# A vision layer: alpha columns in PSUM, and weight maxima spread by TensorE instead of GpSimd

**Profile.** How to read it: one execution, slowest core, us unless ns; L and a number is a source line. 1 busy time by engine, 2 the same in 40 slices (tenths; PEclk the granted TensorE clock), 3 DMA queues, 4 the chain that set the end, 5 groups by cost and what they waited for, 6 DMA issues and landing times.

```text
span 1509.1 us, 39860 instructions
## 1 busy us (share of the span) xinstructions
PE 1286.4 (85%) x15482; PEld 870.5 (58%) x15482; DVE 1054.9 (70%) x1734; ACT 719.1 (48%) x2794; POOL 219.4 (15%) x442
## 2 busy tenths in 40 slices
PE   2367723689999999999999999999999999999975
PEld 2245623566666666666666666666666666666632
DVE  6779946667777777777777777777777777777642
ACT  3142326455555555555555555555555555555520
POOL 2366600011111111111111111111111111111000
PEclk9978866799999999999999999999999999999988
DMA  5148833145555555555555555555555555555431
GB/s 193 41 110 211 209 98 101 27 85 106 106 107 106 106 106 106 106 106 106 106 106 106 106 106 106 106 106 106 106 106 106 106 106 106 106 106 108 94 80 49
DMA packets 339131, 161.25 MB, mean 107 GB/s; under 512 B 303504, under 2 KB 322064, under 8 KB 338976
## 3 DMA queue, kind: packets, MB, share of 16 engines
q1 hardware_dynamic: 338976, 158.84, 50.0%
HBM read 49.75 MB, written 33.55 MB: 55 GB/s over the span
## 4 chain that ended last, share of the span: by engine, by line
DVE 23%; PE 20%; ACT 18%; DMA 12%; SPq 12%; issue 10%; POOL 4%; DVEq 0%; POOLq 0%; ACTq 0%
ACT arena L760 14%; DMA arena<-arena 12%; PE ps L524 10%; PE ps L511 8%; SPq L413 8%; DVE arena L1130 4%; DVE arena L1139 2%; DVE arena L982 2%; DVE stage L1182 2%; POOL arena L827 2%; POOL arena L825 2%; DVE arena L1175 2%; SPq L390 1%; ACT stage L776 1%; SPq L364 1%
## 5 line engine op out<-in xcount | busy, mean ns | idle before, releaser
L524 PE MATMUL ps<-arena,wqkv_s 128*128 128x128 f16 x6144 | 360.2, 221 | 0.0
L760 ACT ACTIVATE arena<-arena 128x64 f32<-128x64 f32 x1024 | 339.8, 333 | 39.7 <-DVE arena L1139 39.7
L524 PEld LDWEIGHTS ps<-arena,wqkv_s 128*128 128x128 f16 x6144 | 354.3, 99 | 0.6
L511 PE MATMUL ps<-wo_s,arena 128*128 128x512 f16 x1536 | 336.7, 379 | 1.9 <-DVE arena L1042 1.9
L511 PEld LDWEIGHTS ps<-wo_s,arena 128*128 128x128 f16 x1536 | 150.2, 98 | 183.1 <-issue 2.1
L511 PE MATMUL ps<-wb_s,arena 128*128 128x512 f16 x768 | 173.0, 382 | 29.2 <-DMA arena<-arena 29.2
L847 POOL TENSOR_SCALAR arena<-arena 128x1 f32<-128x1 f32 x64 | 37.5, 587 | 1075.8 <-DVE arena L1216 897.7
L760 ACT ACTIVATION_READ_ACCUMULATOR arena<-arena 128x1 f32 x1024 | 191.4, 187 | 0.0
L511 PE MATMUL ps<-wa_s,arena 128*128 128x512 f16 x768 | 178.6, 383 | 0.0
L694 ACT ACTIVATE arena<-ps 128x512 f16<-128x512 f32 x128 | 76.4, 597 | 212.4 <-PE ps L524 185.2
L1042 DVE TENSOR_TENSOR arena<-ps,arena 128x512 f16<-128x512 f32 x128 | 85.2, 686 | 115.4 <-ACT arena L694 115.3
(11 more groups left out here) (152 smaller groups left out, 1454.7 us busy)
## 6 DMA issues: line engine op xcount, KB each, us to landing
arena<-h_rows SPq DMA_DIRECT2D x64, 512.0 KB, 4.4
h_rows<-arena SPq DMA_DIRECT2D x64, 256.0 KB, 4.2
out_rows<-arena SPq DMA_DIRECT2D x32, 512.0 KB, 3.5
stage<-in_L_attn_Wqkv SPq DMA_DIRECT2D x1, 4352.0 KB, 13.5
stage<-in_L_attn_Wo SPq DMA_DIRECT2D x8, 512.0 KB, 5.8
arena<-in_x SPq DMA_DIRECT2D x16, 128.0 KB, 4.4
wb_s<-in_L_ffn_A_w SPq DMA_DIRECT2D x1, 2048.0 KB, 18.5
stage<-in_L_ffn_B_w SPq DMA_DIRECT2D x1, 2048.0 KB, 8.2
```

What stands on the lines that cost most here:

```text
L511: mm = pe.matmul(dst, xt[:, s, k, :], w[:, ws, k, cols], start=(k == 0 and n == 0), stop=(k == ktiles - 1 and n == 2))
L524: mm = pe.matmul(bank[BANK_OF[user]][:, (m % 4) * P:(m % 4 + 1) * P], wqkv_s[:, ws, k, m * P:(m + 1) * P], x1T[:, s, k, :], start=(k == 0 ...
L760: ins = act.activation(v, v, ACT.Exp, bias=nmax[:, h:h + 1], accum_out=ssum[:, h:h + 1])
```

**Old kernel.**

| what | value |
| --- | --- |
| time, median of 3 runs | 1509.45 us (1508.36 to 1509.58) |
| the profiled execution: its own time, its span | 1510.9 us, 1509.1 us |
| busy: TensorE, VectorE, ScalarE, GpSimd | 85%, 70%, 48%, 15% |
| first r product of chunk 0 (L982) starts | 53.29 us |
| last contraction (L464, x16) starts, and its length | 184.35 us, 5.30 us |
| the two halves of the Wqkv maximum (L943, L1001) | 4.68 and 4.67 us |
| the split of one eighth of Wqkv on VectorE (L1012) | 1.40 us |
| GpSimd idle before the second maximum of all partitions (L799 at 73.40 us) | 6.06 us |
| "issue" in the chain of waits from 204.02 us, ahead of the first rstd (L847) | 7.31 us |
| DMA: a chunk of h, an eighth of Wo, a chunk of x | 1.05, 0.52 and 0.13 MB |

**Computes.**

```python
A = jnp.exp(A_abslog + 1j * A_phase)          # (64 h, 64 n)
dtA = jnp.log(A)
Cc = (x[..., 0] + 1j * x[..., 1]) * (A - 1.0) / dtA
K = jnp.exp(dtA[:, :, None] * jnp.arange(1024.))
h = 2.0 * jnp.einsum('chn,hnl->chl', Cc, K).real     # (64 c, 64 h, 1024 l)
...
h = h + attention(layernorm(h)) @ Wo     # 32 heads of 32, one k and v head, alibi, causal over 64 rows
z = layernorm(h) @ A_w.T                 # 64 experts of rank 8, gated by the top 16 of a router
h = h + (z * gate) @ B_w.T * 2
```

**Patch.** The exponent's product for the tables goes from GpSimd to VectorE. The part alpha of the tables is written to four PSUM banks (4 to 7), the rest stays in SBUF; the r products read alpha from PSUM. The contractions of a chunk go to two banks (2 and 3) in turn instead of four. The router's product leaves its bank by a ScalarE copy into `router`. The maximum of Wqkv is taken in one reduction before the chunks. `partition_all_reduce` and GpSimd's `scale_of_all` are gone: TensorE multiplies the column of maxima, broadcast, with the identity (`spread_max`), and VectorE reduces the result in PSUM. The product for h and its stores in runs of 1 KB stay.

```diff
         bank = {name: ps[:, n, :] for n, name in enumerate(BANKS)}
+        k_bank = [ps[:, 2 + e, :] for e in range(2)]
+        alpha = [ps[:, 4 + 2 * v:6 + 2 * v, :].rearrange("p b (h k) -> p (b h) k", k=NA) for v in range(2)]
...
+            def spread_max(w, to):
+
+                pe.wait_ge(wmax, w + 1)
+                pe.matmul(to, scales[:, w, 0:1].broadcast_to([P, P]), eye, start=True, stop=True).then_inc(wmax_spread, 1)
+
...
                 for h in range(HC):
-                    wait(pe, krow_ready, HC * (n - 1) + h + 1)
+                    wait(pe, krow_ready, HC * n + h - 1)
                     for q in range(2):
-                        mm = pe.matmul(ps[:, 4 + h, q * RW_:(q + 1) * RW_],
+                        mm = pe.matmul(k_bank[h % 2][:, q * RW_:(q + 1) * RW_],
                                        d_full[b][:, h * DW_ + q * P:h * DW_ + (q + 1) * P],
                 chunk_turn(b, 0, b)
+            spread_max(RW, ps[:, 2, 0:P])
+            pe.wait_ge(router_out, 1)
+            spread_max(QW, ps[:, 3, 0:P])
+            pe.wait_ge(wscale, QW + 1)
             chunk_contract(0, 0)
...
             pe.wait_ge(krow_ready, SEQ)
+            spread_max(AW, bank["sc3"][:, 0:P])
...
                     fill("kv", i, product(bank["small"][:, 0:2 * DH], x1T, wqkv_s, KT, slice(HID, QKV)))
+                    if isinstance(i, int) and i == 0:
+                        spread_max(OW, bank["sc3"][:, 0:P])
+                    if preparing:
+                        take_bank(pe, "s_3", i)
+                        spread_max(BW, bank["sc3"][:, 0:P])
                     take_bank(pe, "q_0", i)
...
                     product_part(bank["wide0"], x2T, wa_s, KT, slice(0, BOT), 0, 2)
+                if isinstance(i, int) and i == 0:
+                    pe.wait_ge(wscale, OW + 1)
                 if on("attn"):
...
             act.activation(keysT_s[:, :], ps[0:RDIM, 2, 0:NE], cp).then_inc(keys_Ts, 1)
+            act.wait_ge(router_filled, 1)
+            act.activation(router, ps[:, 3, :], cp).then_inc(router_out, 1)
             act.wait_ge(exponent_ready, 1)
...
             act.wait_ge(wscale, RW + 1)
-            act.activation(wr_s[:, 0, :, :].rearrange("p k e -> p (k e)"), ps[:, 3, :], cp,
+            act.activation(wr_s[:, 0, :, :].rearrange("p k e -> p (k e)"), router, cp,
                            scale=scales[:, RW, 4:5]).then_inc(router_hi, 1)
                     act.wait_ge(k_stored[b], 64 * j)
-                for h in range(HC):
-                    wait(act, k_ready, HC * n + h + 1)
-                    act.activation(krow[b][:, h * HALF:(h + 1) * HALF], ps[:, 4 + h, :], cp).then_inc(krow_ready, 1)
+                for u in range(HC):
+                    wait(act, k_ready, HC * n + u + 1)
+                    act.activation(krow[b][:, u * HALF:(u + 1) * HALF], k_bank[u % 2], cp).then_inc(krow_ready, 1)
...
             pool.memset(quarter[:, 1:2], -math.pi / 2).then_inc(quarter_set, 1)
-            pool.wait_ge(poles_copied, 2)
-            pool.wait_ge(tab_in, 16)
-            pool.tensor_tensor(etab, aT.unsqueeze(2).broadcast_to([P, SEQ, TK]),
-                               times[:, 0, :].unsqueeze(1).broadcast_to([P, SEQ, TK]),
-                               ALU.mult).then_inc(exponent_ready, 1)
-
-            def scale_of_all(w):
-
-                pool.wait_ge(wmax, w + 1)
-                pool.partition_all_reduce(scales[:, w, 1:2], scales[:, w, 0:1], P, RMAX).then_inc(wmax_all, 1)
-
...
                 chunk(b, b)
-            scale_of_all(QW)
             with pool.Fori(1, CHUNKS // 2) as j:
                     chunk(2 * j + b, b)
-            scale_of_all(AW)
             phase1_over(pool)
...
             dve.wait_ge(poles_copied, 2)
+            dve.wait_ge(tab_in, 16)
+            dve.tensor_tensor(etab, aT.unsqueeze(2).broadcast_to([P, SEQ, TK]),
+                              times[:, 0, :].unsqueeze(1).broadcast_to([P, SEQ, TK]),
+                              ALU.mult).then_inc(exponent_ready, 1)
             wrap(phT, phT, g4[:, 3, :])
...
-            def weight_scale(w):
-
-                dve.wait_ge(wmax_all, w + 1)
+            def weight_scale(w, spread):
+
+                dve.wait_ge(wmax_spread, w + 1)
+                link(dve.tensor_reduce(scales[:, w, 1:2], spread, AX, ALU.max))
                 link(dve.tensor_scalar(scales[:, w, 1:2], scales[:, w, 1:2], 1e-30, None, ALU.max))
...
-            dve.wait_ge(wqkv_in, 16)
-            wqkv_cut = KT // 2 * QKV
-            dve.tensor_reduce(scales[:, QW, 1:2], stage[:, 0:wqkv_cut], AX, ALU.max, apply_absolute_value=True)
-            dve.wait_ge(router_filled, 1)
-            weight_max(RW, ps[:, 3, :])
+            dve.wait_ge(router_out, 1)
+            weight_max(RW, router)
...
+            dve.wait_ge(wqkv_in, 16)
+            weight_max(QW, stage[:, :])
+
             dve.wait_ge(pole_read, 2)
-            link(dve.tensor_tensor(vtab[0], vtab[0], etab, ALU.mult))
-            weight_scale(RW)
-            link(dve.tensor_tensor(vtab[1], vtab[1], etab, ALU.mult))
+            rest = slice(NA, TK)
+            for v in range(2):
+                dve.tensor_tensor(alpha[v], vtab[v][:, :, A_COLS], etab[:, :, A_COLS], ALU.mult)
+                link(dve.tensor_tensor(vtab[v][:, :, rest], vtab[v][:, :, rest], etab[:, :, rest], ALU.mult))
+            weight_scale(RW, ps[:, 2, 0:P])
+            weight_scale(QW, ps[:, 3, 0:P])
...
-            dve.wait_ge(router_hi, 1)
-            dve.scalar_tensor_tensor(wr_s[:, 1, :, :].rearrange("p k e -> p (k e)"), ps[:, 3, :], scales[:, RW, 4:5],
-                                     wr_s[:, 0, :, :].rearrange("p k e -> p (k e)"),
-                                     ALU.mult, ALU.subtract).then_inc(router_lo, 1)
-
                 def r_product(dst, v):
-                    alpha = vtab[v][:, hs, A_COLS].unsqueeze(3).broadcast_to([P, HC, NA, NB])
-                    beta = vtab[v][:, hs, B_COLS].unsqueeze(2).broadcast_to([P, HC, NA, NB])
-                    return dve.tensor_tensor(dst.rearrange("p (h a b) -> p h a b", h=HC, a=NA), alpha, beta, ALU.mult)
+                    a = alpha[v][:, hs, :].unsqueeze(3).broadcast_to([P, HC, NA, NB])
+                    b = vtab[v][:, hs, B_COLS].unsqueeze(2).broadcast_to([P, HC, NA, NB])
+                    return dve.tensor_tensor(dst.rearrange("p (h a b) -> p h a b", h=HC, a=NA), a, b, ALU.mult)
...
                 chunk(b, b)
-            link(dve.tensor_reduce(scales[:, QW, 2:3], stage[:, wqkv_cut:KT * QKV], AX, ALU.max,
-                                   apply_absolute_value=True))
-            dve.tensor_tensor(scales[:, QW, 0:1], scales[:, QW, 1:2], scales[:, QW, 2:3], ALU.max).then_inc(wmax, 1)
+            dve.wait_ge(router_hi, 1)
+            dve.scalar_tensor_tensor(wr_s[:, 1, :, :].rearrange("p k e -> p (k e)"), router, scales[:, RW, 4:5],
+                                     wr_s[:, 0, :, :].rearrange("p k e -> p (k e)"),
+                                     ALU.mult, ALU.subtract).then_inc(router_lo, 1)
+
             chunk(2, 0)
-            weight_scale(QW)
             chunk(3, 1)
...
             dve.tensor_reduce(scales[:, OW, 1:2], stage[:, 0:wo_cut], AX, ALU.max, apply_absolute_value=True)
-            weight_scale(AW)
+            weight_scale(AW, bank["sc3"][:, 0:P])
             inv = [scales[:, w, 5:6] for w in range(5)]
...
                     weight_max(BW, stage[:, 0:ZT * HID])
-                    weight_scale(BW)
+                    weight_scale(BW, bank["sc3"][:, 0:P])
                     link(dve.scalar_tensor_tensor(c_ffn, inv[AW], FFN_SCALE, inv[BW], ALU.mult, ALU.mult))
                                       ALU.max).then_inc(wmax, 1)
-                    weight_scale(OW)
+                    weight_scale(OW, bank["sc3"][:, 0:P])
                     link(dve.tensor_tensor(c_proj, inv[QW], inv[OW], ALU.mult))
```

More of the change, by code:

```diff
@@ L29 @@
 AX = mybir.AxisListType.X
-RMAX = bass.bass_isa.ReduceOp.max
 P = 128
@@ L167, in vit_layer @@
         krow = [take(HC * HALF) for _ in range(2)]
+        router = take(KT * NE)
         wq_s = krow[1][0:RDIM, 0:HID]
@@ L238, in vit_layer @@
         wmax = sem("wmax")
-        wmax_all = sem("wmax_all")
+        wmax_spread = sem("wmax_spread")
         wscale = sem("wscale")
@@ L242, in vit_layer @@
         wo_hi, wo_lo = sem("wo_hi"), sem("wo_lo")
+        router_out = sem("router_out")
         router_filled, router_hi, router_lo = sem("router_filled"), sem("router_hi"), sem("router_lo")
@@ L810, in _ @@
             link(pool.tensor_scalar(re, re, -1.0, None, ALU.add), 1)
-            scale_of_all(RW)
             pool.tensor_tensor(t0, re, aT, ALU.mult)
@@ L862, in step @@
                     rstd(0, i + 1)
-                if isinstance(i, int) and i == -1:
-                    scale_of_all(OW)
                 if on("proj"):
                     rstd(1, i - 1)
-                if isinstance(i, int) and i == 0:
-                    scale_of_all(BW)
```

(1 more changed line is left out.)

**Effect.** The kernel now needs 3.3% less time.

The changed kernel takes 1459.39 us (median of 4 runs, 1451.81 to 1463.76) against 1508.9 us (1508.1 to 1509.58): a ratio of 0.9667, 95% interval 0.9626 to 0.9708. The profiled execution has a span of 1456.7 us.

What follows compares the result with a forecast made beforehand. The prediction took the first 200 us, the making of h, to decide the gain, with the tiles after it left alone. Its terms, 11 + 30 + 7 + 2 = 50 us saved, gave 1460 us, range 1446 to 1476.

Steps and rivals of the forecast that it cites:

- The two causes: Making of h: GpSimd's standstill, 5.86 us before and 7.05 after a maximum; r products at 2.25 us alternating with GpSimd's adds.
- Ahead of the chunks: Before the first chunk: with GpSimd's standstill gone, the chunk starts about 11 us earlier, at 42 instead of 53.
- a cycle of 6.2 us on average: Sixteen chunks: 99 us in place of 131, 32 saved, less 2 for only two banks, so 30 won.
- a chunk with a Wqkv split: In the chunks: a cycle of 6.8 us where a Wqkv split (1.4 us) comes along, against 8 before.
- the DMA engines at 6.8 us: Wo stretch of the chunks: DMA engines 83% busy at 210 GB/s, some 6.8 us for 1.7 MB.
- The last chunks: Chunks without a Wqkv split: a cycle of about 5.1 us, against 7 before.
- having two banks: In the chunks: only two banks of product, 2 us taken off the 32 saved.
- TensorE bound: In the chunks: TensorE has 4.8 + 1.3 = 6.1 us per chunk as the clock was.
- both bounds may give way: In the chunks: the DMA engines or the clock may hold a chunk near 7 us, or neither limit holds.
- After the chunks: Between chunks and tiles: 7 us won for the first rstd, 2 more for Wo and B together.
- to pass to the end nearly whole: Tiles after the making of h are unchanged, so what the first 200 us gain or lose reaches the end.
- The way to the other side: Alpha's broadcast read from PSUM takes 4 us, not 1.2: chunk near 11 us, end at 1530 us; slower given 0.04.

**Why the prediction was right.**

The main cause of the outcome: GpSimd's `partition_all_reduce` had cost 32 us, through the standstill before and after it and the slower TensorE behind one of them, and the turns that VectorE took with GpSimd 16 us. With the maxima alone put back on GpSimd the kernel took 1491.77 us, with alpha alone put back in SBUF 1475.15, with both 1507.37, against 1459.39 for the change and 1509 before. The two shares stand for the end of the kernel; in the chunks, where they meet, they overlap by some 9 us (19.6 and 21.2 us lost apart, 32.1 together). 1460 us had been forecast, in a range of 1446 to 1476. The two causes are the ones forecast; of the time of a chunk the sum came out and its parts did not.

- Ahead of the chunks, the forecast let the first r product start 11 us earlier, at 42 us. It started at 42.93, 10.4 earlier. With GpSimd's maxima put back it starts at 50.03, so 7.1 us are the standstill; the other 3.2 are the exponent's product on VectorE and what goes with it, as with alpha put back too it starts at 50.06 against 53.29 before. In the kernel before GpSimd waited 5.9 us before the instruction of 0.4 us and 7.0 after it. For the second maximum the forecast read 5.7 us before it; the row has 6.06, and the 5.7 (5.68) belong to the third. The Trainium skill, "GPSIMD Engine Reference", section "Instruction dispatch", says that the first call of a freshly loaded kernel pays a load of about 6 us that no instruction of the profile shows. The trace agrees before the instruction (5.68 to 6.06 us), and has it at each of the first three maxima and not at the first alone; the 7 us after it stand in this case's rows as well.
- In the chunks, a cycle of 6.2 us on average and 30 us won were forecast. The starts of the contractions are 6.17 us apart on average (50.18 to 142.74, fifteen steps), where they were 8.26 apart. From the first r product to the start of the last contraction, the stretch that the forecast put at 131 us and at 101 after the change, it is 99.8 us, so 31.3 were won; to the end of the last contraction it is 104.7 us instead of 136.4. The r product went from 2.25 to 1.22 us as said. The Trainium skill, "SBUF — State Buffer", section "Who interferes with whom", states that a VectorE instruction with two SBUF inputs contends with a GpSimd instruction that reads SBUF, and one with at most one such input does not. The trace agrees: 2.36 us for two r products from SBUF beside an idle GpSimd, 4.48 beside a working one, and 2.34 for two from PSUM beside a working one.
- The inside of that term was wrong in its parts, in both directions, and that the average came out at 6.2 is in part luck. For a chunk with a Wqkv split the forecast had 6.8 us, which its own terms don't give (4.9 + 1.4 = 6.3 us of VectorE), and it had the DMA engines at 6.8 us where a Wo load comes along. From 88 to 112 us both come along, and the chunks come at 5.86 us: VectorE has no idle time there (4.7 us of products, 1.4 of split, which overlap a little). The last chunks were to come at 5.1 us, as no split goes with them, and came at 6.1. Wo loads still go with most of them, and the DMA engines are 95% busy at 257 GB/s; with half of h's stores left out they come at 5.1. And for having two banks 2 us were put down: in two chunks the cycle is 7.5 us, since TensorE waits 2.5 us for a bank while ScalarE scales half of Wqkv (4.47 us) between its copies. Against 5.86 us that is some 3 us lost, but no run changed the number of banks alone. The rows of the changed kernel, TensorE and then ScalarE:

```profile
71.78 2.00 PE L472 MATMUL ps<-arena 128*128 128x256 f32 x8 [2.50 <-ACT arena L682]
```

```profile
66.78 4.47 ACT L691 ACTIVATE wqkv_s<-stage,scales 128x1088 f16<-128x1088 f32 x4
```

- The forecast's TensorE bound of 6.1 us per chunk was read at the old clock, and did not hold: chunks of 5.86 us lie below it. The granted clock from 60 to 150 us was 1.00, where it had been 0.74 to 0.87 between 80 and 200, and a contraction took 3.8 us, a turn of x 1.2: 5.0 together. The forecast named this ("both bounds may give way") and did not count it. The windows of the kernel before:

```profile
80.00:110.00 30.00, 19.93 (x151) 16.14 (x152) 26.46 (x16) 15.73 (x21) 20.74 (x8) 0.74 0.38 87
...
150.00:200.00 50.00, 36.55 (x251) 28.77 (x250) 43.20 (x36) 19.08 (x32) 26.01 (x14) 0.86 0.75 186
```

- After the chunks, 7 us were forecast for the first rstd and 2 for Wo and B. The way from the first statistics to the normalised tile fell from 11.4 to 3.9 us, 7.5 less, and 2.2 more were won up to the first exponentials.
- What is won ahead of the tiles was to pass to the end nearly whole, and it did: 55.1 us of lead at the first product with B (292 us in the changed kernel), 52.4 at the end. 4.7 us of it went in two tiles, with the 3.20 us wait for a transposing DMA and the lower clock behind it.
- The way to the other side, a broadcast read of alpha from PSUM in 4 us, did not come: the r product took 1.22 us.

Left open: why that transposition ahead of the second tile's product takes longer, and why the clock fell behind it. The wait before the second tile's product with B is 3.20 us in the changed kernel, 2.27 with alpha in SBUF and 3.36 with half of h, and 1.28 to 1.40 in the three kernels whose maxima GpSimd makes; no run varied it alone.

**What to carry to other kernels.**

An operation of 0.4 us on GpSimd may cost 13 us of its time, half before and half after it (`partition_all_reduce` did here): look at the idle time marked "issue" on both sides of each one that is unlike its neighbours, and at whether the chain of waits passes there. A maximum over partitions is had by one product with the identity and one reduction from PSUM, some 1.1 us. Where VectorE's products and GpSimd's adds share a loop, see whether one operand of the products can lie in PSUM; and before counting the gain, find the next limit of each stretch apart, for here there were three in sixteen chunks: a bank held up by ScalarE, VectorE itself, and the DMA engines or their queue.

**What was not expected of the hardware.**

- The 7 us after `partition_all_reduce` come with the next ordinary instruction and not with a memset. With the maxima put back on GpSimd, memsets ran at 183.24 to 184.6 us, as soon as the DMA that they waited for had landed, and the first rstd still started only at 195.16, with 6.7 us of "issue" after its statistics were there. The 6 us ahead of the operation can be hidden: for the maximum of Wo, where GpSimd had been idle for 10 us, it started 0.14 us after VectorE's last step.

```profile
183.24 0.95 POOL L837 MEMSET arena<- 128x1024 f16 x1 [8.31 <-DMA h_rows<-arena]
184.24 0.20 POOL L838 MEMSET arena<- 128x128 f32 x1
184.50 0.10 POOL L839 MEMSET arena<- 128x1 f32 x1
195.16 0.25 POOL L847 TENSOR_SCALAR arena<-arena 128x1 f32<-128x1 f32 x1 [10.56 <-issue]
...
207.37 0.38 POOL L801 PARTITION_ALL_REDUCE scales<-scales  x1 [10.07 <-DVE scales L1234]
```

- A short wait in a busy stretch may be paid twice, and need not: 3.20 us of idle TensorE were followed by 24 products of 8.13 us instead of 5.35. With half of h's stores left out the same 24 products came after the same work and 3.36 us of idle time, and took 5.35; the granted clock from 329.8 to 336 us was 1.00. The length of the wait alone doesn't decide it.

```profile
329.83 5.35 PE L526 MATMUL ps<-wb_s,arena 128*128 128x512 f16 x24 [3.36 <-DMA arena<-arena]
```

- The changed kernel's runs spread over 12 us (1451.81 to 1463.76), those of the kernel before in the same set over 1.5; no trace here says why.
